# A language-model tower on one core: the last layer's bias, residual and order of work are changed

**Profiler page.** The page is one execution under the profiler, slowest core; times in us unless marked ns, Lnnn a source line. Parts: engine busy times, 40 slices in busy tenths (PEclk is TensorE's granted clock), DMA queues, the critical chain, the costliest instruction groups (busy, mean ns, idle before and its releaser), DMA issues. The chain is left out here.

```text
span 2953.6 us, 54709 instructions
## 1 busy us (share of the span) xinstructions
PE 2693.5 (91%) x20242; PEld 1883.9 (64%) x20242; DVE 2767.7 (94%) x1662; ACT 2189.4 (74%) x3950; POOL 2618.9 (89%) x923
## 2 busy tenths in 40 slices
PE   1799999999998989898999999999989899949999
PEld 1566767667676767676767667666767676734443
DVE  6899999999999999999999999999999999967776
ACT  2769796978787887878796969787878878634443
POOL 2699999999999999999999999999999998945453
PEclk9899999999999999999999999999999999979999
DMA  4002020201010110202020202010110102026664
GB/s 138 1 2 87 2 87 2 87 2 62 27 58 30 39 49 4 85 2 88 2 87 2 87 2 87 2 58 30 50 38 25 63 2 86 1 104 224 217 223 170
DMA packets 43563, 178.07 MB, mean 60 GB/s; under 512 B 7273, under 2 KB 9073, under 8 KB 35122
## 3 DMA queue, kind: packets, MB, share of 16 engines
q1 hardware_dynamic: 29714, 136.36, 12.6%
q10 hardware_dynamic: 11552, 37.85, 3.9%
q0 software_dynamic: 2048, 0.53, 0.5%
HBM read 106.01 MB, written 67.63 MB: 59 GB/s over the span
## 5 line engine op out<-in xcount | busy, mean ns | idle before, releaser
L422 POOL TENSOR_TENSOR s_hs<-s_hs,cbc 128x2048 f32<-128x2048 f32 x512 | 2306.8, 4552 | 70.4 <-DVE s_hs L797 63.5
L797 DVE TENSOR_TENSOR_SCAN s_hs<-da,slot 128x1024 f32<-128x1024 f32 x1024 | 2255.8, 2264 | 32.6 <-PE slot L628 24.2
L509 ACT ACTIVATE da<-dtt,s_aneg 128x508 f32<-128x508 f32 x2048 | 1282.7, 706 | 25.8 <-DVE s_hs L797 23.5
L628 PE MATMUL slot<-diag,u_tok 64*128 64x256 f32 x8192 | 1175.4, 406 | 111.7 <-DVE s_hs L797 104.8
L657 PE MATMUL yp<-s_ident,s_hs 128*128 128x128 f32 x8192 | 1119.1, 280 | 13.5 <-POOL s_hs L422 12.6
L657 PEld LDWEIGHTS yp<-s_ident,s_hs 128*128 128x128 f32 x8192 | 884.7, 142 | 313.7 <-issue 252.1
L628 PEld LDWEIGHTS slot<-diag,u_tok 64*128 64x128 f32 x8192 | 713.3, 188 | 386.5 <-DVE s_hs L797 228.4
L948 POOL TENSOR_TENSOR w<-v,m 128x1024 f32<-128x1024 f32 x64 | 150.5, 2352 | 180.6 <-DVE m L1095 180.6
L459 ACT ACTIVATE ez<-pp,knee 128x1024 f32<-128x1024 f32 x64 | 71.2, 1112 | 252.5 <-PE pp L665 252.5
L529 ACT ACTIVATE diag<-id,bmat 128x64 f32<-128x64 f32 x1024 | 250.4, 335 | 0.0
L1023 PE MATMUL acc<-s_wq,qt 128*128 128x512 bf16 x1024 | 244.3, 382 | 0.0
(11 more groups left out here) (153 smaller groups left out, 1326.3 us busy)
## 6 DMA issues: line engine op xcount, KB each, us to landing
cbc<-c_scratch SPq DMA_DIRECT2D x64, 1024.0 KB, 4.7
h_scratch<-h2o SPq DMA_DIRECT2D x16, 2048.0 KB, 7.3
h_in<-h_scratch ACTq DMA_DIRECT2D x64, 512.0 KB, 4.4
out_h<-o SPq DMA_DIRECT2D x64, 512.0 KB, 4.2
s_hs<-in_ffn_wT ACTq DMA_DIRECT2D x8, 512.0 KB, 9.2
s_eraw<-in_lora_down,s_idcur POOLq DMA_INDIRECT x64, 3.6
s_wst<-part SPq DMA_DIRECT2D x6, 129.5 KB
c_scratch<-ct SPq DMA_DIRECT2D x16, 32.0 KB, 1.6
```

Of the source, the lines that this page charges most:

```text
L422: nc.gpsimd.tensor_tensor(h, h, cbc[:, 4 * n:4 * n + 4, :].rearrange("p n (b t) -> p b n t", b=GB), ALU.mult).then_inc(p_ready, 1)
L509: m = nc.scalar.activation(da[:, gi % NDA, :, i, 1:SEQ], dtt[:, (k // 2) % 2, k % 2, :].rearrange("p (b t) -> p b t", b=GB)[:, :, 1:SEQ], ...
L628: m = nc.tensor.matmul(to[:, :, half * HALF:(half + 1) * HALF], ut[rows, (k // 2) % 2, 2 * pr + half, (k % 2) * P:(k % 2 + 1) * P], diag[r ...
L797: nc.vector.tensor_tensor_scan(hs[:, u % NHS, :], da[:, (u // 2) % NDA, 2 * (u % 2):2 * (u % 2) + 2, :, :].rearrange("p b n t -> p (b n t) ...
```

**Timings so far.**

| what | value |
|---|---|
| time, median of 3 runs | 2954.75 us (2953.77 to 2954.93) |
| profiled execution, its span | 2955.37 us, 2953.6 us |
| last stage, first `v` to the end of the span | 2627.34 to 2953.6 us |
| busy in 2700 to 2800 us: TensorE, VectorE, ScalarE, GpSimd | 100.0, 77.3, 47.9, 49.4 us |
| granted TensorE clock, DMA share there | 1.00, 0.64 |
| one sequence to the next (products at 2800.14 and, 20 sequences on, at 2895.08 us) | 4.75 us |
| mean of one `w` (GpSimd), `q`, `m`, `o` (VectorE) | 2.35, 1.21, 0.68, 1.28 us |
| one `e` in 2650 to 2900 us | 0.72 us |
| DMA share of loads, of stores in 2700 to 2800 us | 30.5%, 33.7% |
| store of `o`, issue to landing | 4.2 us |

**Reference program.**

```python
h = embed(x)                                    # (64, 128, 1024)
h = h + scan_layer(layernorm(h))
h = h + ffn(layernorm(h), weight, bias)

def ffn(x, weight, bias):
    fp8_x, x_inv_scale = quantize_tensorwise(xm)           # amax over the whole tensor / 448
    fp8_wt, w_inv_scale = quantize_tensorwise(weight.T)
    acc = matmul(fp8_x, fp8_wt)                            # (8192 x 1024) x (1024 x 1024)
    return acc * (x_inv_scale * w_inv_scale) + bias
```

**Patch.** The scan stage stores h straight in the output tensor; the last stage loads its rows from there, and GpSimd adds `o` onto them with an accumulating DMA. VectorE's last operation reads a bias row, spread over all partitions once, in the place of h. The two bias products per sequence, and the seven VectorE operations and three copies that split the bias in parts, go. VectorE's order in a turn becomes e, m, q, o. The store of the fourth sequence before is issued after each `w`. The rows of h are reloaded once `v` is made, not once `o` is made. The turns are written out in the program.

```diff
-        h2v = d["h2"].rearrange("(b p) c -> p b c", p=P)
+        h2v = d["out"].rearrange("(b p) c -> p b c", p=P)
...
-        brow = sb("brow", [1, 2, DIM], FP32)
-        bpart = sb("bpart", [1, 3, DIM], BF16)
-        bst = sb("bst", [3, DIM], BF16)
-        ones3 = sb("ones3", [3, P], BF16)
+        bias = sb("bias", [P, DIM], FP32)
...
-            body(0)
-            with engine.Fori(1, TURNS) as i:
+            for i in range(TURNS):
...
-            sp.dma_start(brow[:, 0, :], d["ffn_b"]).then_inc(bias_in, 16)
-            sp.wait_ge(bpart_ok, 1)
-            for i in range(3):
-                sp.dma_start(bst[i:i + 1, :], bpart[:, i, :]).then_inc(bst_in, 16)
+            sp.dma_start(bias[:, :], d["ffn_b"].to_broadcast([P, DIM])).then_inc(bias_in, 16)
+
+        @block.gpsimd
+        def _(pool):
+            def store(n):
+
+                pool.wait_ge(o_ready, n + 1)
+                nc.gpsimd.dma_start(ov[:, n, :], o[:, n % OP, :], accum_op=ALU.add).then_inc(o_out[n % OP], 16)
 
             def body(i):
                 for j in range(UN):
-                    sp.wait_ge(o_ready, i * UN + (j + 1))
-                    sp.dma_start(ov[:, bass.ds(i * UN + j, 1), :].rearrange("p o c -> p (o c)"), o[:, j % OP, :]).then_inc(o_out[j % OP], 16)
-
-            turns(nc.sync, body)
+                    n = i * UN + j
+                    pool.wait_ge(m_ready, n + 1)
+                    if n >= 2:
+                        pool.wait_ge(q_ready, n - 1)
+                    nc.gpsimd.tensor_tensor(w[:, j % 2, :], v[:, j % 2, :], m[:, j % 2, :], ALU.add).then_inc(w_ready, 1)
+                    if n >= 4:
+                        store(n - 4)
+
+            turns(nc.gpsimd, body)
+            for n in range(BATCH - 4, BATCH):
+                store(n)
             for j in range(OP):
-                sp.wait_ge(o_out[j], 16 * (BATCH // OP))
-
-        @block.gpsimd
-        def _(pool):
-            def body(i):
-                for j in range(UN):
-
-                    pool.wait_ge(m_ready, i * UN + (j + 1))
-                    if not (static(i, 0) and j < 2):
-                        pool.wait_ge(q_ready, i * UN + (j - 1))
-                    nc.gpsimd.tensor_tensor(w[:, j % 2, :], v[:, j % 2, :], m[:, j % 2, :], ALU.add).then_inc(w_ready, 1)
-
-            turns(nc.gpsimd, body)
+                pool.wait_ge(o_out[j], 16 * (BATCH // OP))
...
-                        act.wait_ge(o_ready, i * UN + (j - 3))
+                        act.wait_ge(v_ready, i * UN + (j - 3))
...
-                for n in range(2):
+                for h in range(2):
                     for k in range(KT):
-                        nc.tensor.matmul(acc[:, j % 2, n * HD:(n + 1) * HD], qt[:, j % 2, k, :],
-                                         wq[:, k, n * HD:(n + 1) * HD], start=k == 0, stop=False)
-                    if static(i, 0) and j == 0 and n == 0:
-                        pe.wait_ge(bst_in, 48)
-                        pe.wait_ge(ones3_ok, 1)
-
-                    t = nc.tensor.matmul(acc[:, j % 2, n * HD:(n + 1) * HD], ones3[:, :], bst[:, n * HD:(n + 1) * HD],
-                                         start=False, stop=True)
+                        t = nc.tensor.matmul(acc[:, j % 2, h * HD:(h + 1) * HD], qt[:, j % 2, k, :],
+                                             wq[:, k, h * HD:(h + 1) * HD], start=k == 0, stop=k == KT - 1)
                 t.then_inc(acc_ready, 1)
...
-            def bias_parts():
-
-                nc.vector.memset(ones3[:, :], 1.0).then_inc(ones3_ok, 1)
-                link(nc.vector.reciprocal(cm[:, 2:3], cm[:, 3:4]))
-                dve.wait_ge(bias_in, 16)
-                link(nc.vector.tensor_scalar(brow[:, 0, :], brow[:, 0, :], cm[0:1, 2:3], None, ALU.mult))
-                link(nc.vector.tensor_copy(bpart[:, 0, :], brow[:, 0, :]))
-                link(nc.vector.tensor_tensor(brow[:, 1, :], brow[:, 0, :], bpart[:, 0, :], ALU.subtract))
-                link(nc.vector.tensor_copy(bpart[:, 1, :], brow[:, 1, :]))
-                nc.vector.tensor_tensor(bpart[:, 2, :], brow[:, 1, :], bpart[:, 1, :], ALU.subtract).then_inc(bpart_ok, 1)
...
+                if static(i, 0) and j == 0:
+                    dve.wait_ge(bias_in, 16)
+                nc.vector.scalar_tensor_tensor(o[:, j % OP, :], acc[:, j % 2, :], cm[:, 3:4], bias[:, :],
                                                ALU.mult, ALU.add).then_inc(o_ready, 1)
 
             def body(i):
                 for j in range(UN):
                     exponent(i, j)
+                    constant(i, j)
                     if not (static(i, 0) and j < 1):
                         gi, gj = (i, j - 1) if j >= 1 else (i - 1, UN - 1)
                         rounded(gi, gj)
-                    constant(i, j)
-                    if static(i, 0) and j == 0:
-                        bias_parts()
```

More of the change, by code:

```diff
@@ L912, in ffn_stage @@
         e_done = sem("f_e_done")
-        m_ready, w_ready, bpart_ok, bst_in, ones3_ok = (sem("f_" + n) for n in ("m_ready", "w_ready", "bpart_ok", "bst_in", "ones3_ok"))
+        m_ready, w_ready = (sem("f_" + n) for n in ("m_ready", "w_ready"))
         block = ctx.enter_context(nc.Block())
-        h2v = d["h2"].rearrange("(b p) c -> p b c", p=P)
+        h2v = d["out"].rearrange("(b p) c -> p b c", p=P)
         ov = d["out"].rearrange("(b p) c -> p b c", p=P)
         def turns(engine, body):
-            body(0)
-            with engine.Fori(1, TURNS) as i:
+            for i in range(TURNS):
                 body(i)
@@ L988, in body @@
                         load(i + 1, j - 4)
[L990 to L996, removed]
+            for i in range(TURNS):
+                body(i, i == TURNS - 1)
             qt_copy(TURNS - 1, UN - 2)
@@ L1106, in output @@
                     dve.wait_ge(o_out[j % OP], i * (16 * UN // OP) + 16 * (j // OP))
-                nc.vector.scalar_tensor_tensor(o[:, j % OP, :], acc[:, j % 2, :], cm[:, 3:4], h2[:, j, :],
+                if static(i, 0) and j == 0:
+                    dve.wait_ge(bias_in, 16)
+                nc.vector.scalar_tensor_tensor(o[:, j % OP, :], acc[:, j % 2, :], cm[:, 3:4], bias[:, :],
                                                ALU.mult, ALU.add).then_inc(o_ready, 1)
@@ L1130, in build @@
 def build(nc, d):
-    d["h2"] = nc.dram_tensor("h2_scratch", (BATCH * SEQ, DIM), FP32, kind="Internal").ap()
     d["c"] = nc.dram_tensor("c_scratch", (GROUPS, STATE, GT), FP32, kind="Internal").ap()
```

**After the run.** About level: a run takes 0.2% less time than it did.

The changed kernel takes 2947.91 us (median of 14 runs, 2944.83 to 2952.26) against 2954.29 us for the kernel before in the same comparison (14 runs): a ratio of 0.998, 95% interval 0.9972 to 0.9988. It is faster by 0.2%, and the profiled execution spans 2947.1 us in place of 2953.6.

A forecast was written before the change was run, and what follows sets the result against it. The prediction took a lane shared by VectorE's e, m, q and GpSimd's w to stand right behind TensorE. 2954.75 - 6 (middle) - 5 (start) + 2 (end) = 2946 us, range 2922 to 3004.

The forecast's parts named there:

- The lane: Last stage: e, m, q and w share one lane, about 4.6 us a sequence in either order; saves 6 us in all.
- TensorE's need after the change: Last stage: without two bias products of 0.31 us each, TensorE needs 4.12 us per sequence; alone that would give 40 us.
- The start: Start of the last stage: seven bias operations, 6.8 us of VectorE, go; 5 us of it counted as saved.
- The end: End of the program: the store issued by GpSimd costs 2 us more.
- The rival: Last stage: GpSimd's DMA issue lengthens the shared lane by up to 0.9 us a sequence, near 3005 us; slower 0.41.
- Transfers, the other way to a slower kernel: Last stage: adding DMAs that read and write device memory could make transfers the limit; no size given; slower overall 0.41.

**Why the prediction was right, and which term was off.**

**What set the outcome.** The change takes work from TensorE, and TensorE was only just ahead of a second limit. GpSimd's sum w does not run beside VectorE's exponent e or its rounding q, and VectorE's constant m needs e and is needed by w. So the four form one lane, which in the old order took 4.72 us a sequence where TensorE needed 4.75. Taking the bias products alone out of the old kernel brought one sequence from 4.747 to 4.729 us, though TensorE then needed only 3.9. With w halved in the changed kernel one sequence fell from 4.66 to 3.99 us and the kernel to 2906.0 us, and its chain was TensorE's again: the lane is what holds the changed kernel. That is why a kernel relieved of two products per sequence gained 6.4 us and not the 54 that 0.85 us of products in each of 64 sequences would make. What it gained, 13 us, came from the start of the stage, from VectorE's new order and from the first and last few sequences; it lost 7 us of that at the program's end.

**The lane, about 4.6 us a sequence in the old and in the new order, 6 us saved: the lane is right, the part of the order was missed.** The prediction added the lane up from an e that waited for a w and from a small GpSimd operation held up by a VectorE operation with two SBUF inputs: 4.78 us, less an assumed 0.15 for overlaps. (That is 4.63, which would save 0.12 us a sequence and 7.7 in all; it went on with 0.1 and 6.) Measured, the lane took 4.72 us in the old order and 4.63 in the new one, 4.66 with the adding DMA. So the bias products alone were worth 0.018 us a sequence, not 0.1; the rest of the 0.086 us comes from the order, which the prediction put at nothing, and that its 0.1 came out nearly right is in part luck. With VectorE's old order put back into the changed kernel one sequence took 4.725 us and the kernel 2952.1 us. In the new order w is already waiting for the lane while q runs; in the old one it started only on m's signal, 0.09 us after m. The old order's 4.71 us could have been read in the trace before, from one e to the next at the stage's start. Between the first and the last output 8.4 us were saved: 5.1 at this pace, and 3.3 in the first two and last three distances, where the lane is not full and which the prediction did not count.

**TensorE's need after the change, 4.12 us: mis-sized, without effect.** The prediction charged a bias product 0.31 us, from its start to the next group's. In the run with w halved, 16 products take 3.45 us, 0.216 each; before, a sequence's 16 products and two bias products took 4.30 us (the last distance of two outputs). So a bias product cost (4.30 - 3.45) / 2 = 0.43 us, and TensorE needs 3.90 us.

**The start, 5 us saved: right.** From the first normalized row to the first output 23.1 us became 18.7, 4.4 us less, and 18.5 with the bias preparation alone taken out of the old kernel.

**The end, 2 us lost: mis-sized, the largest error of the sum.** From the last output operation to the end of the program 4.6 us became 11.4, a loss of 6.8 us. The prediction counted 2 us for the store issued by GpSimd. With a plain store from GpSimd, which lands in 2.9 us, the end was still 10.3 us; with SyncE doing the last waits it was 11.6; in the old kernel without the bias products and with the new order, where SyncE issues the store, it was 4.5. So most of it comes with issuing the last DMA from GpSimd: the adding makes 1.3 us at the most (with the old order put back, the adding kernel's end was 10.2), and who waits makes nothing. What the program does in that time no record shows, and why it takes it stays open.

**The rival, GpSimd's DMA issue held between e and m at up to 0.9 us a sequence: wrong in size.** The issue takes 0.87 to 1.42 us, but it falls beside VectorE's e, m and q, while w could not run anyway: against the store from SyncE it costs 0.034 us a sequence, and a plain store issued by GpSimd cost nothing (4.626 us a sequence). Transfers, the other way to a slower kernel, did fill the DMA engines (share 1.01), and still went faster as soon as w was halved.

The sum in the end: 0.5 us before the stage (spread of the profiles), 4.4 and 8.4 us saved, 6.8 us lost, 6.5 us in all against 9 predicted. The middle saved 2.4 us more than predicted and the end lost 4.8 more; that the time came out within 2 us is helped by these two errors working against each other. The new order with the bias left out and the store and residual left as they were took 2941.0 us, 14.0 us less than before, where the change gives 6.4: the adding DMA, which makes room for the bias on VectorE, takes back about half.

**What to carry to other kernels.**

Before taking work from the busiest engine, add up the next loop behind it, and count as one lane the operations of two engines that make each other wait: here the two stood at 4.75 and 4.72 us, and 0.85 us of TensorE time per sequence was worth 0.02 us. An instruction that is much longer than its shortest record (w 3.25 against 2.34, e 1.65 against 0.69) was waiting inside, so its "busy" engine was not full; shorten what it waits for. Try the order of work in such a lane on its own: here it was worth 0.1 us a turn and the two products 0.02. A DMA moved to GpSimd was cheap where GpSimd would wait anyway, but look at the program's end as well, where it cost more than in 64 turns.

**What the runs showed that was not expected.**

- A product of 3 rows of weights between products of 128 rows cost TensorE 0.43 us, twice the 0.216 us of one with 128 rows. In the old kernel's profile its weight load began 0.42 us after the load before it had ended, and 0.01 us before its own product (2704.82 and 2704.83 us). The Trainium skill, "TensorEngine Tiling (Array Packing)", section "Key Properties", says that changing the tiling mode drains TensorE; the doubled time agrees with that, but no run here shows whether the 3-row product changes the mode, or separates the drain from another cause.
- An adding DMA of 512 KB to device memory took 2.6 times the DMA engines' time of a plain one from the same queue (71.6% against 27.4% for 11.38 and 11.12 MB in 100 us) and landed in 7.1 in place of 3.3 us. At a share of 1.01 the engines still took 16% more of the same transfers when asked (13.16 MB at 71.1%), so a full share on that queue does not show a limit.
- From the issue of GpSimd's last DMA to the end of the program passed 9.8 us after the change, 8.6 in its old order, 8.7 with a plain store and 10.0 with SyncE waiting; where SyncE issued the last store, the program ended 3.3 us after the end of the last o. The kernel before had GpSimd issue DMAs too, the last at 2313 us, and its end is short: it is the DMA issued near the end that goes with the long one.
